# A macaron transformer block on eight cores: casts, bias adds, row loads, block lag and projection banks moved

## The chip, the cores and the metric

The kernel runs on all 8 cores of one Trainium2 chip. Each core computes one batch element of 2048 rows by itself; nothing is exchanged. The metric is the device time in microseconds (us) of the slowest core.

## The reference, cut

```python
def _layernorm(x, eps=1e-5): return (x - mean(x)) / sqrt(var(x) + eps)

def ffn(x):                       # DIM 1024, HIDDEN 3072, int32 weights / 127
    return (silu(x @ wg.T) * (x @ wu.T)) @ wd.T

def attn(x):                      # 16 heads of 64, 128 random features
    q, k, v = heads(x @ Wq) * s, heads(x @ Wk) * s, heads(x @ Wv)
    qp, kp = phi(q), phi(k)       # phi: exp(x @ omega.T - |x|^2/2 - rowmax) / sqrt(128) + 1e-6
    # causal linear attention: running sums of kp (x) v and of kp
    out = num / (den + 1e-6)
    h = inner_layernorm(x + out @ Wo, eps=1e6, gamma, beta)
    return relu(h @ W1 + b1) @ W2 + b2      # DFF 4096

x = x + 0.5 * ffn(_layernorm(x))
x = x + attn(_layernorm(x))
x = x + 0.5 * ffn(_layernorm(x))
```

The input is (8, 2048, 1024) float32, the weights are float32 and int32; the kernel multiplies in bfloat16.

## The kernel before

A core's 2048 rows are four blocks of 512 rows, `b` = 0 to 3. `x_tm` holds all rows in float32, rows on partitions, as 16 tiles `xt(t)` of 128 rows. A norm's output is transposed into `fmX`, `fmY` or `fmZ` (features on partitions) and multiplied by weights that stream through `ring`, eight slots of 512 KB in bfloat16. The order of all work is written out by hand, engine by engine, and kept together by semaphores; each engine runs its list strictly in order.

**First pass.** The first feed-forward of blocks 0 and 1 is interleaved. A slot of gate and up weights is loaded from int32 by a casting DMA that GpSimd (POOL) issues (`ring<-gu_i`, 1 MB read), used by a `pair` (16 matmuls of 128x512: gate, then up) for block 0 and, `LAG` slots later, by a pair for block 1, and stored as bfloat16 by SyncE (SP) for later use (`gu_b<-ring`). POOL reloads a slot when its second pair has run and its store has landed. SP also loads the rows of the blocks (`x_tm<-xin`). The down projection of both blocks (line 1049) follows. Blocks 2 and 3 run later with stored weights.

**Norms.** `dve_ln_stats` on VectorE (DVE), `pool_ln_rstd` on POOL, `dve_ln_xform` on DVE, then eight transposes on TensorE (PE) and a copy on ScalarE (ACT), or from the fifth norm on a DMA transpose issued by SP. A tick is a point at which the other work of a stage hands over to such side work (two of them to a pair).

**Attention.** `attn(b, ticks)` spreads 75 steps over the ticks of other work. Item `t` = `i` at step `s` = 2i: `pe_proj` (lines 457, 458) writes `P_PS`, DVE takes the row maximum (465), ACT the exponential (478), DVE scales (486); `pe_delta`, the transposes of the features (on PE in block 0, by `sp_ftr`, line 525, afterwards), `pe_scores` (555), `dve_mask`, `pe_out` (581, 586) and `dve_tail` (605) follow in later steps. `pool_state` (544) waits for `pe_out` of its item.

**The inner norm.** After attention of block b and `wo(b)`, DVE computes statistics and line 396 normalizes four tiles of 128x1024; SP transposes them by DMA into `c_buf` (406), ACT applies gamma and beta (416, eight instructions), and PE starts `w1(b)` (941). For block 0, `w1(0)` comes directly behind the key and value projections of block 1; for later blocks other work stands between.

**Other weights.** q, k, v, o, w1 and w2 are cast from float32 in DRAM by 48 DMAs (`cast_piece`, line 801, 1 MB read and 512 KB written each) that POOL issues between its other steps. POOL also adds the last bias `b2` to the rows (877, 128x1024 in float32), before `w2(b)`'s result is added.

## Time and profile before

| what | us |
|---|---|
| median of 3 runs (lowest, highest) | 1804.19 (1801.78, 2139.16) |
| the profiled execution's own time | 1808.77 |
| its span, first to last instruction of the slowest core | 1806.9 |
| spans of the eight cores | 1796.0 to 1806.9 |
| busy: PE, DVE, ACT, POOL | 1752.5, 781.8, 443.6, 185.8 |

The profile is of the slowest core (core 0). The highest of the three runs was disturbed. "SPq" and the like are the queue side of an engine, where DMAs are issued; an issue that lasts long means that the queue could not take it at once. "L907" is line 907 of the kernel before.

### The profile page before, as it was taken

To read this page: it belongs to the slowest core of one execution; us is meant where nothing else is said; L and a number is where in the kernel's file an instruction comes from. 1 tells how busy PE (TensorE), PEld (TensorE's weight loads), DVE (VectorE), ACT (ScalarE), POOL (GpSimd) and SP (SyncE) were. 2 spreads that over 40 slices of the span, in tenths; PEclk is the share of its full clock that TensorE was granted. 3 is DMA by queue.
4 is the path that set the end of the run, shared out by engine and by line. 5 is a ranking of instruction groups with operands and counts; after the bars stand their busy time and mean duration, and the time that the engine had idled before them with its cause. 6 is when DMAs were issued, how large, how long until landed. Compare 5 with 4: busy or idle time off the path is not lost.

```text
span 1806.9 us, 29620 instructions; the slowest of 8 cores (1796.0 to 1806.9 us)
## 1 busy us (share of the span) xinstructions
PE 1752.5 (97%) x9106; PEld 836.9 (46%) x9287; DVE 781.8 (43%) x1697; ACT 443.6 (25%) x983; POOL 185.8 (10%) x355
## 2 busy tenths in 40 slices
PE   7989999999999969999999999999999999999999
PEld 3434444444455424444444444444444444444444
DVE  5443215511687254656465433567543110431341
ACT  2121001202454125422332430233241130010110
POOL 3110101100011130103100000300001100000000
PEclk9999999999999989999999999999999999999999
DMA  8999999999878794877556675846566564544543
GB/s 163 202 244 198 192 187 180 200 217 187 217 168 199 170 202 141 171 175 189 170 150 173 177 212 186 203 138 173 172 193 196 169 176 152 171 160 155 200 153 105
DMA packets 198902, 324.56 MB, mean 180 GB/s; under 512 B 125792, under 2 KB 125920, under 8 KB 198752
## 3 DMA queue, kind: packets, MB, share of 16 engines
q1 hardware_dynamic: 185936, 277.49, 53.8%
q0 software_dynamic: 12240, 44.11, 17.4%
q8 instruction: 83, 1.36, 0.3%
q10 hardware_dynamic: 576, 1.05, 0.3%
q14 instruction: 67, 0.55, 0.1%
HBM read 311.12 MB, written 52.43 MB: 201 GB/s over the span
## 4 chain that ended last, share of the span: by engine, by line
PE 86%; DMA 7%; SPq 3%; DVE 2%; issue 1%; ACT 1%; POOL 0%; DVEq 0%; ACTq 0%; POOLq 0%
PE d_ps L907 31%; PE d_ps L964 30%; PE d_ps L941 17%; PE a_ps L1049 2%; PE d_ps L1049 2%; DMA gu_b<-ring 2%; DMA ring<-gu_i 2%; DMA ring<-gu_b 1%; SPq L406 1%; SPq L702 1%; DMA x_tm<-xin 1%; PE a_ps L457 1%; PE a_ps L555 1%; PE a_ps L458 1%; SPq L709 1%
## 5 line engine op out<-in xcount | busy, mean ns | idle before, releaser
L964 PE MATMUL d_ps<-ring,big 128*128 128x512 bf16 x2124 | 483.0, 380 | 2.8
L964 PEld LDWEIGHTS d_ps<-ring,big 128*128 128x128 bf16 x2176 | 207.5, 98 | 233.6 <-issue 2.4
L907 PE MATMUL d_ps<-fmX,ring 128*128 128x512 bf16 x1106 | 260.2, 382 | 16.8 <-DMA ring<-gu_i 13.0
L1113 ACT ACTIVATE th_t<-d_ps 128x512 f32<-128x512 f32 x192 | 114.9, 598 | 632.7 <-PE d_ps L907 631.1
L907 PE MATMUL d_ps<-fmZ,ring 128*128 128x512 bf16 x1124 | 253.5, 379 | 1.5
L1228 DVE SCALAR_TENSOR_TENSOR th_t<-th_t,d_ps 128x512 f32<-128x512 f32 x192 | 131.6, 686 | 219.8 <-ACT th_t L1113 219.4
L478 ACT ACTIVATE ftm<-a_ps,nmax 128x128 bf16<-128x128 f32 x512 | 145.9, 368 | 234.8 <-DVE nmax L465 229.1
L907 PEld LDWEIGHTS d_ps<-fmX,ring 128*128 128x128 bf16 x1136 | 107.9, 98 | 134.3 <-issue 20.8
L907 PE MATMUL d_ps<-fmY,ring 128*128 128x512 bf16 x751 | 168.6, 379 | 0.9
L907 PEld LDWEIGHTS d_ps<-fmZ,ring 128*128 128x128 bf16 x1152 | 110.6, 98 | 126.1
L941 PE MATMUL d_ps<-fmX,ring 128*128 128x512 bf16 x624 | 143.6, 383 | 15.8 <-ACT fmX L416 14.8
L941 PE MATMUL d_ps<-fmY,ring 128*128 128x512 bf16 x625 | 140.7, 379 | 0.8
L1233 DVE SCALAR_TENSOR_TENSOR big<-d_ps,th_t 128x512 bf16<-128x512 f32 x168 | 116.2, 692 | 48.9 <-PE d_ps L907 43.3
L465 DVE TENSOR_REDUCE nmax<-a_ps 128x4 f32<-128x512 f32 x128 | 88.1, 688 | 92.3 <-PE a_ps L458 91.4
L1145 ACT ACTIVATE big<-d_ps,b1c_s 128x512 bf16<-128x512 f32 x128 | 88.0, 690 | 142.9 <-PE d_ps L941 142.6
L907 PEld LDWEIGHTS d_ps<-fmY,ring 128*128 128x128 bf16 x768 | 75.1, 98 | 90.1
L544 POOL CAST sb<-Sf 128x130 bf16<-128x130 f32 x120 | 37.4, 311 | 685.0 <-PE a_ps L586 619.8
L941 PEld LDWEIGHTS d_ps<-fmX,ring 128*128 128x128 bf16 x640 | 61.4, 99 | 84.9 <-issue 17.2
L941 PEld LDWEIGHTS d_ps<-fmY,ring 128*128 128x128 bf16 x640 | 61.3, 98 | 70.1
L1136 ACT ACTIVATE qkv<-d_ps 128x512 bf16<-128x512 f32 x64 | 38.2, 597 | 213.2 <-PE d_ps L941 213.2
L1293 DVE SCALAR_TENSOR_TENSOR x_tm<-d_ps,x_tm 128x512 f32<-128x512 f32 x32 | 21.8, 690 | 137.2 <-PE d_ps L964 137.2
L1260 DVE SCALAR_TENSOR_TENSOR x_tm<-d_ps,x_tm 128x512 f32<-128x512 f32 x48 | 32.6, 689 | 111.3 <-PE d_ps L964 111.1
(89 smaller groups left out, 1402.0 us busy)
## 6 DMA issues: line engine op xcount, KB each, us to landing
ring<-gu_b SPq DMA_DIRECT2D x144, 512.0 KB, 4.4
ring<-w_b SPq DMA_DIRECT2D x128, 512.0 KB, 4.2
ring<-d_b SPq DMA_DIRECT2D x72, 512.0 KB, 4.3
w_b<-w_f POOLq DMA_DIRECT2D x32, 512.0 KB, 11.4
ring<-gu_i POOLq DMA_DIRECT2D x24, 512.0 KB, 13.5
gu_b<-ring SPq DMA_DIRECT2D x24, 512.0 KB, 20.3
ring<-q_b SPq DMA_DIRECT2D x16, 512.0 KB, 5.0
ring<-k_b SPq DMA_DIRECT2D x16, 512.0 KB, 3.8
```

What stands on the lines that cost most here:

```text
L465: e.tensor_reduce(nmax[:, (t % 2) * 4:(t % 2) * 4 + 4], P_PS[:, :].rearrange("p (a b) -> p a b", a=4), axis=AX.X, op=ALU.max, negate=True) ...
L478: r = e.activation(ftm[:, o + j * 128:o + (j + 1) * 128], P_PS[:, j * 128:(j + 1) * 128], AF.Exp, bias=nmax[:, (t % 2) * 4 + j:(t % 2) * 4 ...
L544: e.tensor_copy(state_of(sb, t), state_of(Sf, t)).then_inc(s_sb, 1)
L907: r = e.matmul(d_ps[bank][:, :], ring[:, so + g * 1024 + k * 128:so + g * 1024 + (k + 1) * 128], xT[:, k * 512:(k + 1) * 512], start=(k == ...
L941: r = e.matmul(d_ps[bank][:, :], ring[:, so + j * 1024 + k * 128: so + j * 1024 + (k + 1) * 128], xT[:, k * 512:(k + 1) * 512], start=(k = ...
L964: r = e.matmul(d_ps[t][:, :], lhs[:, o:o + 128], ring[:, so + i * 512:so + (i + 1) * 512], start=(s == 0 and i == 0), stop=(s == n_slots - ...
L1049: r = e.matmul(acc[:, :], (big, qkv)[t // 4][:, o:o + 128], ring[:, so + i * 512:so + (i + 1) * 512], start=(s == 0 and i == 0), stop=(s = ...
L1113: e.activation(th_t[:, (n % 2) * 512:(n % 2 + 1) * 512], d_ps[2 * (n % 2)][:, :], AF.Tanh, scale=TANH_SC).then_inc(s_tanh, 1)
L1136: e.activation(qkv[:, o + i * 512:o + (i + 1) * 512], d_ps[i % 4][:, :], AF.Identity, scale=SCALE_QK).then_inc(s_qke, 1)
L1145: e.activation(big[:, f * 512:(f + 1) * 512], d_ps[f % 4][:, :], AF.Relu, bias=b1c[:, f:f + 1]).then_inc(s_relu, 1)
L1228: e.scalar_tensor_tensor(th_t[:, o:o + 512], th_t[:, o:o + 512], 1.0, d_ps[2 * (n % 2)][:, :], ALU.add, ALU.mult).then_inc(s_gm, 1)
L1233: e.scalar_tensor_tensor(dst, d_ps[2 * (n % 2) + 1][:, :], H_SC, th_t[:, o:o + 512], ALU.mult, ALU.mult).then_inc(s_h, 1)
```

## The change

Six edits, all in the order of work or in buffers; nothing is computed differently.

- `LAG` is 1 instead of 4: the second block's pair for a slot comes one slot after the first block's. Its norm no longer runs on ticks 2 to 5 but at once, before the second pair; 16 matmuls on zeros stand ahead of it on PE. The rows of block 1 are asked for when those of block 0 are there, and slots 1 and up after row tile 5 has landed.
- The rows of blocks 2 and 3 come one tile at a time with the stores of slots 10 to 13 and 25 to 28, not four at a time ahead of slots 5 and 7. Block 2's norm sits on ticks from 48, not 24.
- Six early casts of the first pass are spaced differently (same number).
- Casts in attention 0 come every 5 steps up to step 61 (13 of them), not every 7 (11); four come in attention 1; the four beside `wo(0)` and the two ahead of the bias adds are gone.
- The bias adds of blocks 0 to 2 move into the next block's attention, steps 8, 16, 24 and 32.
- From attention 1 on, odd items project into `T_PS`, and `pe_proj` waits for the exponential of the item before last.

```diff
-LAG = 4
+LAG = 1
...
+        def p_of(t):
+            return T_PS if t >= FX and t % 2 else P_PS
         def pe_proj(e, t):
...
-            if t > 0:
+            if t > FX:
+                e.wait_ge(s_exp, t - 1)
+            elif t > 0:
                 e.wait_ge(s_exp, t)
-            e.matmul(P_PS[:, 0:256], q_of(t), omT[:, :], start=True, stop=True)
+            ps = p_of(t)
+            e.matmul(ps[:, 0:256], q_of(t), omT[:, :], start=True, stop=True)
...
+        def pool_b2(e, b, j):
+            e.wait_ge(s_b2r, 16)
+            e.wait_ge(s_y, 8 * (b + 1))
+            e.tensor_tensor(xt(4 * b + j), xt(4 * b + j), b2r[:, :],
+                            op=ALU.add).then_inc(s_b2x, 1)
         def pool_attn(e, b):
             for s in range(NSTEP):
                 i = s // 2
                 if s % 2 == 0 and 0 <= i - 5 < 32 and (b < 3 or i - 5 < 24):
                     pool_state(e, 32 * b + i - 5)
-                if b == 0 and s % 7 == 1:
+                if (b == 0 and s % 5 == 1 and s < 62) or (b == 1 and s % 5 == 1 and s < 20):
                     cast_piece(e)
+                if b > 0 and s in (8, 16, 24, 32):
+                    pool_b2(e, b - 1, s // 8 - 1)
...
-            e.wait_ge(s_lc[0], 16)
+            e.wait_ge(s_x[3], 32)
             for t in range(4, 8):
                 e.dma_start(xt(t), xin[t * 128:(t + 1) * 128, :]).then_inc(s_x[t], 16)
             for n in range(SL_GU2):
-                if n in (5, 7):
-                    for t in range(4 * (n // 2), 4 * (n // 2) + 4):
-                        e.dma_start(xt(t), xin[t * 128:(t + 1) * 128, :]).then_inc(s_x[t], 16)
-                if n == 12:
+                if 10 <= n < 14 or 25 <= n < 29:
+                    t = n - 2 if n < 14 else n - 13
+                    e.dma_start(xt(t), xin[t * 128:(t + 1) * 128, :]).then_inc(s_x[t], 16)
+                if n == 15:
                     e.dma_start(b2r[:, :], b2r_in).then_inc(s_b2r, 16)
...
-            e.dma_start(slot(1), slots[1][0], max_dma_last_dim=8192).then_inc(s_lc[1], 16)
             pool_ln_rstd(e, LN1, 0, 2)
             pool_ln_rstd(e, LN1, 0, 3)
+            e.wait_ge(s_x[5], 16)
+            e.dma_start(slot(1), slots[1][0], max_dma_last_dim=8192).then_inc(s_lc[1], 16)
...
             for b in range(NB):
                 pool_attn(e, b)
-                if b == 0:
-                    for i in range(N_O):
-                        e.wait_ge(s_wo, 4 * i + 1)
-                        cast_piece(e)
...
-                if b == 0:
-                    cast_piece(e)
-                    cast_piece(e)
-                e.wait_ge(s_b2r, 16)
-                e.wait_ge(s_y, 8 * (b + 1))
-                for j in range(4):
-                    e.tensor_tensor(xt(4 * b + j), xt(4 * b + j), b2r[:, :],
-                                    op=ALU.add).then_inc(s_b2x, 1)
+            for j in range(4):
+                pool_b2(e, 3, j)
...
             def first(k):
-                pe_ln_tick(e, LN1, 1, k, 2, 1, 1)
-                pe_ln_tick(e, LN1, 2, k, 24, 6, 5)
+                if k == 1:
+                    busy(16)
+                    for j in range(4):
+                        pe_ln_transpose(e, LN1, 1, j, j)
+                        if j < 3:
+                            busy(3)
+                pe_ln_tick(e, LN1, 2, k, 48, 8, 5)
```

PE at the start, before. Line 922 is the first pair, 907 the later pairs, 345 the transposes of a norm (`fmX` is block 0, `fmY` block 1), 1008 matmuls on zeros.

```order
L922 MATMUL d_ps<-fmX,ring 128x256 x32
L907 MATMUL d_ps<-fmX,ring 128x512 x24
L345 MATMUL a_ps<-ident,lntm 128x128 x8
L907 MATMUL d_ps<-fmX,ring 128x512 x8
L345 MATMUL a_ps<-ident,lntm 128x128 x8
L907 MATMUL d_ps<-fmX,ring 128x512 x8
L345 MATMUL a_ps<-ident,lntm 128x128 x8
L907 MATMUL d_ps<-fmX,ring 128x512 x8
L345 MATMUL a_ps<-ident,lntm 128x128 x8
L907 MATMUL d_ps<-fmX,ring 128x512 x16
L907 MATMUL d_ps<-fmY,ring 128x512 x16
```

PE at the same place in the changed kernel, where 927 is the first pair, 912 the later pairs and 1013 the matmuls on zeros.

```order
L927 MATMUL d_ps<-fmX,ring 128x256 x32
L1013 MATMUL d_ps<-zero 128x512 x16
L345 MATMUL a_ps<-ident,lntm 128x128 x8
L1013 MATMUL d_ps<-zero 128x512 x3
L345 MATMUL a_ps<-ident,lntm 128x128 x8
L1013 MATMUL d_ps<-zero 128x512 x3
L345 MATMUL a_ps<-ident,lntm 128x128 x8
L1013 MATMUL d_ps<-zero 128x512 x3
L345 MATMUL a_ps<-ident,lntm 128x128 x8
L912 MATMUL d_ps<-fmX,ring 128x512 x16
L912 MATMUL d_ps<-fmY,ring 128x512 x16
```

The four transposes, which stood between the second and the fifth pair, now stand ahead of the second, and the blocks alternate from there on.

POOL around the end of attention 0 and the start of attention 1, before: 801 is a cast, 286 and 289 the reciprocal deviations of the inner norm, 877 the bias adds, 544 a state copy that waits for PE.

```order
L544 CAST sb<-Sf 128x2x65
L801 DMA w_b<-w_f 128x2048 x4
L286 TENSOR_SCALAR veps<-mv 128x1
L289 TENSOR_TENSOR rstd<-veps,phalf 128x1
L286 TENSOR_SCALAR veps<-mv 128x1
L289 TENSOR_TENSOR rstd<-veps,phalf 128x1
L286 TENSOR_SCALAR veps<-mv 128x1
L289 TENSOR_TENSOR rstd<-veps,phalf 128x1
L286 TENSOR_SCALAR veps<-mv 128x1
L289 TENSOR_TENSOR rstd<-veps,phalf 128x1
L801 DMA w_b<-w_f 128x2048 x2
L877 TENSOR_TENSOR x_tm<-x_tm,b2r_s 128x1024 x4
```

The same in the changed kernel, from the last reciprocal deviation of that norm on: 819 is a cast, 685 a bias add, 552 the state copy.

```order
L289 TENSOR_TENSOR rstd<-veps,phalf 128x1
L819 DMA w_b<-w_f 128x2048 x2
L685 TENSOR_TENSOR x_tm<-x_tm,b2r_s 128x1024
L552 CAST sb<-Sf 128x2x65
L819 DMA w_b<-w_f 128x2048
L552 CAST sb<-Sf 128x2x65 x3
L819 DMA w_b<-w_f 128x2048
L685 TENSOR_TENSOR x_tm<-x_tm,b2r_s 128x1024
```

Four casts ahead of the norm are gone. Two casts (steps 1 and 6) and one add (step 8) come ahead of the first state copy, which is the first entry of attention 1 that waits for PE; the other two casts and three adds come behind state copies.

## Rows read from the trace of the kernel before

**Rows 1.** Cores: span and mean granted TensorE clock of the slowest.

```profile
core 0: 1806.9 us, clock 0.992
```

**Rows 2.** Waits of PE, whole span: us in total, times, longest.

```profile
PE d_ps L941 <- ACT fmX L416: 14.8, 1, 14.8
PE d_ps L907 <- DMA ring<-gu_i: 13.0, 5, 4.4
PE a_ps L457 <- ACT ftm L478: 3.7, 7, 1.2
...
PE a_ps L581 <- DVE aotm L605: 1.8, 1, 1.8
```

**Rows 3.** Timeline of the start: start us, us, what.

```profile
13.49 0.67 DVE L279 BATCH_NORM_STATS2 bst<-x_tm 128x6 f32<-128x512 f32 x1
...
16.19 2.95 SPq L698 DMA_DIRECT2D x_tm<-xin  x4
...
22.00 3.40 PE L907 MATMUL d_ps<-fmX,ring 128*128 128x512 bf16 x15
...
23.35 0.68 DVE L279 BATCH_NORM_STATS2 bst<-x_tm 128x6 f32<-128x512 f32 x1
...
25.48 0.57 POOL L289 TENSOR_TENSOR rstd<-veps,phalf 128x1 f32<-128x1 f32 x1
...
32.83 0.69 DVE L279 BATCH_NORM_STATS2 bst<-x_tm 128x6 f32<-128x512 f32 x1
```

**Rows 4.** The chain that ended last, in order of time, first 206 us.

```profile
6.59 9.53 DMA ring<-gu_i
...
137.22 10.74 PE d_ps L907 x49
...
205.37 3.45 PE d_ps L1049 x16
```

**Rows 5.** Timeline of PE near 125 us.

```profile
125.78 5.18 PE L907 MATMUL d_ps<-fmX,ring 128*128 128x512 bf16 x16 [4.45 <-DMA ring<-gu_i]
```

**Rows 6.** Line 702, the rows of blocks 2 and 3 (eight DMAs).

```profile
DMA to landing us min/median/max: 27.1/42.5/48.4
```

**Rows 7.** Timeline of the inner norm of block 0.

```profile
642.10 12.87 DVE L396 TENSOR_SCALAR big<-big,mv,rstd 128x1024 bf16<-128x1024 f32 x4
643.02 20.65 SPq L406 DMA_TRANSPOSE fmX<-big  x2
643.99 1.14 POOL L801 DMA_DIRECT2D w_b<-w_f  x2
645.15 9.26 POOL L877 TENSOR_TENSOR x_tm<-x_tm,b2r_s 128x1024 f32<-128x1024 f32 x4
...
648.80 13.98 PE L964 MATMUL d_ps<-ring,fmY 128*128 128x512 bf16 x63
...
664.39 4.95 SPq L406 DMA_TRANSPOSE fmX<-big  x2
...
671.51 5.74 ACT L416 ACTIVATE fmX<-fmX,gbc_s 128x512 bf16<-128x512 bf16 x8 [21.85 <-DMA fmX<-big]
...
677.61 3.57 PE L941 MATMUL d_ps<-fmX,ring 128*128 128x512 bf16 x8 [14.83 <-ACT fmX L416]
```

**Rows 8.** Line 396, the transforms of the inner norms of blocks 0 to 2: duration ns min/median/max.

```profile
L396 DVE TENSOR_SCALAR big<-big,mv,rstd x12: 792/806/10489, 642.1 to 1160.9; 128x1024 bf16<-128x1024 f32 x12
```

**Rows 9.** Timeline of the inner norm of block 1, DVE and ACT.

```profile
852.00 4.99 DVE L396 TENSOR_SCALAR big<-big,mv,rstd 128x1024 bf16<-128x1024 f32 x4
...
863.96 5.75 ACT L416 ACTIVATE fmZ<-fmZ,gbc_s 128x512 bf16<-128x512 bf16 x8 [5.22 <-DMA fmZ<-big]
```

**Rows 10.** Line 326, DMA transposes of a norm in attention 0, casts beside them.

```profile
DMA to landing us min/median/max: 6.1/6.8/9.2
```

**Rows 11.** Timeline of attention 1: the first feature transpose, and the first scores that read it.

```profile
684.30 1.20 SPq L525 DMA_TRANSPOSE ffm<-ftm  x1
...
696.55 0.28 PE L555 MATMUL a_ps<-ffm 128*128 128x128 bf16 x2
```

More of the change, by code:

```diff
@@ L454, in pe_proj @@
                 e.wait_ge(s_om, 16)
-            if t > 0:
+            if t > FX:
+                e.wait_ge(s_exp, t - 1)
+            elif t > 0:
                 e.wait_ge(s_exp, t)
-            e.matmul(P_PS[:, 0:256], q_of(t), omT[:, :], start=True, stop=True)
-            e.matmul(P_PS[:, 256:512], k_of(t), omT[:, :], start=True,
+            ps = p_of(t)
+            e.matmul(ps[:, 0:256], q_of(t), omT[:, :], start=True, stop=True)
+            e.matmul(ps[:, 256:512], k_of(t), omT[:, :], start=True,
                      stop=True).then_inc(s_pk, 1)
@@ L465, in dve_rowmax @@
             e.tensor_reduce(nmax[:, (t % 2) * 4:(t % 2) * 4 + 4],
-                            P_PS[:, :].rearrange("p (a b) -> p a b", a=4),
+                            p_of(t)[:, :].rearrange("p (a b) -> p a b", a=4),
                             axis=AX.X, op=ALU.max, negate=True).then_inc(s_rm, 1)
@@ L478, in act_exp @@
                 r = e.activation(ftm[:, o + j * 128:o + (j + 1) * 128],
-                                 P_PS[:, j * 128:(j + 1) * 128], AF.Exp,
+                                 p_of(t)[:, j * 128:(j + 1) * 128], AF.Exp,
                                  bias=nmax[:, (t % 2) * 4 + j:(t % 2) * 4 + j + 1])
@@ L815, in pool_program @@
                             ALU.mult, ALU.mult).then_inc(s_nmr, 1)
-            e.dma_start(slot(1), slots[1][0], max_dma_last_dim=8192).then_inc(s_lc[1], 16)
             pool_ln_rstd(e, LN1, 0, 2)
             pool_ln_rstd(e, LN1, 0, 3)
-            e.dma_start(slot(2), slots[2][0], max_dma_last_dim=8192).then_inc(s_lc[2], 16)
+            e.wait_ge(s_x[5], 16)
+            e.dma_start(slot(1), slots[1][0], max_dma_last_dim=8192).then_inc(s_lc[1], 16)
             pool_ln_rstd(e, LN1, 1, 0)
             pool_ln_rstd(e, LN1, 1, 1)
-            e.wait_ge(s_x[6], 16)
-            e.dma_start(slot(3), slots[3][0], max_dma_last_dim=8192).then_inc(s_lc[3], 16)
+            e.dma_start(slot(2), slots[2][0], max_dma_last_dim=8192).then_inc(s_lc[2], 16)
             pool_ln_rstd(e, LN1, 1, 2)
             pool_ln_rstd(e, LN1, 1, 3)
-            for n in range(4, RING):
+            for n in range(3, RING):
                 e.dma_start(slot(n), slots[n][0], max_dma_last_dim=8192).then_inc(s_lc[n], 16)
@@ L829, in pool_program @@
             for n in range(RING, SL_GU2):
-                if n in (12, 13, 15, 16):
-                    pool_ln_rstd(e, LN1, 2, (12, 13, 15, 16).index(n))
+                if n in (20, 22, 24, 26):
+                    pool_ln_rstd(e, LN1, 2, (n - 20) // 2)
                 e.wait_ge(slots[n - RING][1], slots[n - RING][2])
@@ L836, in pool_program @@
                             max_dma_last_dim=8192).then_inc(s_lc[n % RING], 16)
-                if n % 5 == 0:
+                if n in (17, 20, 23, 29, 32, 35):
                     cast_piece(e)
@@ L1165, in first @@
             def first(k):
-                act_ln_tick(e, LN1, 1, k, 2, 1, 1)
-                act_ln_tick(e, LN1, 2, k, 24, 6, 5)
+                if k == 1:
+                    for j in range(4):
+                        act_ln_evict(e, LN1, 1, j, j)
+                act_ln_tick(e, LN1, 2, k, 48, 8, 5)
             side = Ticks(first)
@@ L1309, in first @@
             def first(k):
-                dve_ln_tick(e, LN1, 1, k, 2, 1, 1)
-                dve_ln_tick(e, LN1, 2, k, 24, 6, 5)
+                if k == 0:
+                    for j in range(4):
+                        dve_ln_stats(e, LN1, 1, j)
+                        if j > 0:
+                            dve_ln_xform(e, LN1, 1, j - 1)
+                    dve_ln_xform(e, LN1, 1, 3)
+                dve_ln_tick(e, LN1, 2, k, 48, 8, 5)
             side = Ticks(first)
```

## Prediction

> **What bounds the kernel now.** I read the cores first: the slowest ran at 0.992 of full clock [rows 1] and the eight spans lie within 11 us, so no die was disturbed. The table of times says that PE does matmuls for 1752.5 of 1806.9 us; a change that removes none can win only in the 54 us that are left, and where PE ran at its lower clock. The list of PE's waits says which these are [rows 2]: one of 14.8 us for the inner norm of block 0, 13.0 us for weight slots in the first pass, 3.7 us in seven waits for the exponential, 1.8 us for an output of attention. The rest is short gaps. The reader is to see that each edit touches one of these four; I take them in the order of time.
>
> **A. First pass (lag 1, rows later, casts respaced).** PE began the down projection at 205.37 [rows 4]. The second of the 48 pairs began at 22.00 [rows 3], and a pair of 16 matmuls takes 3.45 (the down projection's 16 do, and 49 matmuls take 10.74 [rows 4]), so 47 pairs are 162.2 us; the four transposes of block 2's norm between them add about 1.8. That is the same afterwards. What changes is when it starts and what waits stand in it. The rows of block 1 were asked for at 16.19, behind slot 0, and the last was first used at 32.83, 16.6 us later, with two slots loading beside them [rows 3]. Now they are asked for when tile 3 is in, about 13.3 (its statistics ran at 13.49 [rows 3]), with little beside them. At 16.6 us they come at 29.9; I take 12 us, so 25.3. From the start of a tile's statistics to its reciprocal deviation takes 25.48 + 0.57 - 23.35 = 2.7 us [rows 3]; transform and transposes add some 1.5. So PE's transposes end at 29.6 (34.2 at the late end). Slot 1 is asked for when tile 5 is in, about 20 to 22, and slot 0 took 9.53 [rows 4]: 29.5 to 31.5. PE restarts at 31, pays about 1.7 us of lower clock after its idle (16 matmuls took 5.18 instead of 3.45 after such a gap [rows 5]) and ends at 31 + 162.2 + 1.8 + 1.7 = 196.7, 8.7 us earlier. Ends: 11.7 with the rows at once, 5.5 with them at 29.9. In this the wait near 121 us, 4.45 [rows 5] and a shorter one behind it, is taken as gone: SP had asked for eight row tiles ahead of the stores of slots 5 and 7; they took 27.1 to 48.4 us to land [rows 6], and the stores, which POOL needs before it can reload, queued with them. Now these 4 MB come later, and a slot is needed about 12 us later (two slots' time, since four slots are no longer used at one pair each; slot k at 27 + 6.9k, by two pairs of 3.45). I take **-8**.
>
> **B. Inner norm of block 0 (fewer casts, fewer adds).** A transform takes 0.8 us [rows 8], yet the four that began at 642.10 took 12.87, one of them 10.49 [rows 7, 8]: POOL issued two casts at 643.99 and added from 645.15 to 654.41, and the third transform came through then. SP's first two transposes needed 20.65 us to be issued, to 663.67, and the last two began at 664.39 [rows 7]: they sat behind weight loads that shared the DMA engines with six casts. PE was free at 648.80 + 13.98 = 662.8 and began at 677.61, after a wait of 14.83; its first 8 matmuls took 3.57 instead of 1.75 [rows 7]. The gap cost 14.8 + 1.8 = 16.6 us. The order of the changed kernel shows that two casts and one add still stand right there, since nothing ahead of them waits for PE. So the third transform waits for one add, 645.15 + 2.3 = 647.5, the fourth is done at 649.1, and its transpose is issued behind it. Beside single casts such a transpose landed after 6.1 to 9.2 us, median 6.8 [rows 10]: 656.0; ACT's 5.74 [rows 7] gives 661.8, just ahead of 662.8. Block 1, with no cast near, took 863.96 - 852.00 = 12.0 us from the first transform to ACT [rows 9], which gives 654.1 and 659.8. With 9.2 us PE waits 1.5. If the wait for landing stays at half of ACT's 21.85 [rows 7], 11 more than nothing, PE waits 5 to 7 and pays for the clock. I take a rest of 1.5, near the upper landing: **-15**, ends -7.5 and -16.6.
>
> A rule speaks to the adds that move. The Trainium skill, page "SBUF — State Buffer", section "SBUF: two separate sides", says that VectorE and GpSimd share one port pair under an exclusive lock that is held for a whole instruction. Block 0's row, one transform held over four adds, is more than the rule allows; the four transforms of block 1 in 4.99 us are about what one add costs by it. By the rule each moved add holds one VectorE instruction for up to 2.3 us, nine of them 21 us, if nothing covers it; by block 0's row it would hold until POOL pauses, about 3 us where a deviation follows.
>
> **C. Two projection banks.** The seven waits of 3.7 us [rows 2] are for the exponential of the item just before; waiting for the one before that gives a whole item of time, against waits of 1.2 at most, and nothing else is asked of that wait. The 1.8 us for line 605 hangs on VectorE and may stay or go. Ends -3.7 and -5.5 and the clock behind it, some -7; I take **-4**.
>
> **D. What is added.** (1) Bias adds of 2.3 us (9.26 for four [rows 7]); three in each of attentions 1 to 3 stand behind state copies and so run beside the items. Each may hold VectorE; an item takes a quarter of the 12.2 us from the first transpose to a little after the scores, or 3.7 with its lead [rows 11], so 2.3 is covered by an item's slack. Uncovered it is 21 us, but PE's waits there, seven of half a microsecond, were for a chain that two banks loosen, so I end at +5. (2) Two casts at steps 11 and 16 of attention 1. Behind them on the DMA engines are one feature transpose per item; SP issued the first at 684.30 and PE used it at 696.55 [rows 11], 12.2 us later, against landings of up to 9.2 beside a cast [rows 10]: hidden by that lead, and if it were gone 9.2 each. (3) POOL's deviation for the next norm at step 25 stands behind an add, and VectorE wants it two steps later: a hold of about 1 us. (4) Two casts more in attention 0, where PE waits for nothing but a first slot. The adds are due only at the end of w2, long after. Sum of D: **+1**, ends 0 and +6.
>
> **Sum.** -8 - 15 - 4 + 1 = -26. From the profiled execution's 1808.77 (a span of 1806.9 and 1.9 around it) that is 1782.8; it lay 4.6 above the median of 1804.19, so the median comes to **1778**. The slowest core sets the time; A is smaller on cores that waited less for slots, B and C hold on all.
>
> **Rivals.**
> 1. The first pass stalls again. Stores begin when slot 4 is in, some 43 us; a store and a reload at one to two times slot 0's 9.53 [rows 4] each put the request for row tile 8 between 62 and 81. VectorE wants it in order at tick 48, about 31 + 23 x 3.45 = 110, with PE's banks behind it. The old median landing of 42.5 [rows 6] gives up to 123: a stall of 13, A becomes +5, the time 1791. For it: these landings. Against: eight tiles were asked for at once, now one per store.
> 2. The norm still waits: two casts and the queued loads hold the transposes, B is -7.5 and the time 1785. The skill's page "DMA: Bandwidth & Descriptors", section "SWDGE vs HWDGE vs iDMA", has each DMA engine take turns between the casts' queue and SP's; by that two casts slow a transpose as six do, only for a third as long.
> 3. Slower: the casts of attention 1 hold SP as the norm's first two transposes were held, 20.65 / 2 = 10.3 us each [rows 7]. An item then loses 10.3 - 3.7 = 6.6 us once 12.2 of lead are used. Eight such give 53 - 12 = 41, and 1819; it decides from six on. Against: six casts made that hold, and two last a third as long.
> 4. The change does less than it says: the bytes of slots and rows are the same, so the waits come back elsewhere, but for C: 1800.
> 5. Better: no wait at the norm, line 605's gone, rows early: -11.7 - 16.6 - 7 + 0 = -35, or 1769.
>
> **How the numbers follow.** Forecast (1770 to 1785) 0.63, stall 0.13, norm 0.1, slower 0.03, nothing gained 0.04, better 0.07. The range 1768 to 1794 takes in the first three and most of the last. 2%, about what a measurement of this kernel can tell from no change, is 36 us, or 1768: just beyond the sum of the good ends, so faster 0.08; slower by 2% is 1840, beyond rival 3: 0.01.
>
> **What would show it.** PE's wait for ACT's scaled norm of block 0 is under 3 us and the clock stays full there; the four transforms take under 8 us; the down projection begins near 197, with one wait near 26 to 31 and none near 121; no wait for the exponential. I am wrong if VectorE waits for row tile 8, if PE waits for feature transposes in attention 1, or if the norm's transposes still take over 10 us to be issued.

## The result, and the profile after

The changed kernel took 1795.57 us (median; lowest 1790.48), the kernel before 1804.19 on the same chip: a ratio of 0.9954, 95% interval 0.9938 to 0.9971. It is faster, by 8.6 us, where 26 were forecast and 10 were the least that the range allowed. The profiled execution took 1797.32 us; its slowest core is core 1.

Cores of the changed kernel, span and mean granted TensorE clock:

```profile
core 0: 1788.5 us, clock 0.997
core 1: 1795.7 us, clock 0.996
...
core 3: 1781.7 us, clock 0.999
```

The spans still differ by 14 us although all cores run the same program, so something that varies from core to core is left. The waits of PE on core 1 (us in total, times, longest) answer to [rows 2]:

```profile
PE d_ps L946 <- ACT fmX L416: 10.8, 1, 10.8
PE a_ps L589 <- DVE aotm L613: 5.2, 7, 2.3
PE d_ps L912 <- DMA ring<-gu_b: 3.9, 2, 2.2
...
PE a_ps L563 <- DMA ffm<-ftm: 1.2, 1, 1.2
```

Three things are to be seen. The 13.0 us for slots of the first pass are gone. The wait for the inner norm of block 0 (line 946, 941 before) is 10.8 us instead of 14.8. The wait for the exponential is gone, but line 589 (581 before) now waits seven times for DVE's scaled output instead of once. The 3.9 us for stored weights (`gu_b`) lie in attention 0.

The start of the first pass, timeline of core 1 (start us, us, what), answers to [rows 3]:

```profile
12.02 2.72 SPq L715 DMA_DIRECT2D x_tm<-xin  x4
...
17.35 0.69 DVE L279 BATCH_NORM_STATS2 bst<-x_tm 128x6 f32<-128x512 f32 x1 [0.57 <-DMA x_tm<-xin]
...
19.55 0.63 POOL L837 DMA_DIRECT2D ring<-gu_i  x1 [3.76 <-DMA x_tm<-xin]
...
28.74 0.61 PE L345 MATMUL a_ps<-ident,lntm 128*128 128x128 bf16 x8 [0.61 <-DVE lntm L313]
...
29.18 3.62 PE L912 MATMUL d_ps<-fmX,ring 128*128 128x512 bf16 x16
```

And its chain of work, down to the first matmuls of the down projection, answers to [rows 4]:

```profile
29.35 91.51 PE d_ps L912 x424
...
193.44 3.45 PE d_ps L1059 x16
```

From 29.35 on the chain is PE alone for 91.5 us and, but for the four transposes of block 2's norm, on to 193.44: no slot is waited for.

The inner norm of block 0, timeline of core 1, answers to [rows 7]:

```profile
631.95 5.97 DVE L396 TENSOR_SCALAR big<-big,mv,rstd 128x1024 bf16<-128x1024 f32 x4
...
632.88 12.67 SPq L406 DMA_TRANSPOSE fmX<-big  x2
...
633.84 1.14 POOL L819 DMA_DIRECT2D w_b<-w_f  x2
635.00 2.36 POOL L685 TENSOR_TENSOR x_tm<-x_tm,b2r_s 128x1024 f32<-128x1024 f32 x1
...
638.66 13.98 PE L969 MATMUL d_ps<-ring,fmY 128*128 128x512 bf16 x64
...
646.25 8.78 SPq L406 DMA_TRANSPOSE fmX<-big  x2
...
657.29 5.74 ACT L416 ACTIVATE fmX<-fmX,gbc_s 128x512 bf16<-128x512 bf16 x8 [17.77 <-DMA fmX<-big]
...
663.39 3.57 PE L946 MATMUL d_ps<-fmX,ring 128*128 128x512 bf16 x8 [10.76 <-ACT fmX L416]
```

The transforms are fast now (5.97 instead of 12.87), yet SP needed 12.67 us to issue two transposes that take some 1.2 us each elsewhere, and 8.78 for the other two. Core 1 is the worst core here: over the eight, the four issues take 16.1 us (13.3 to 21.3) instead of 23.4, and the first two of them 6.1 (3.0 to 12.6) instead of 18.3. ACT began 19.4 us after the last transform (15.4 as the mean of the cores); 6.8 to 9.2 had been forecast. The eight matmuls still took 3.57 us: PE's granted clock was 0.63 between 654 and 668 us, where it had idled.

One core is not enough where the cores differ, so here is the whole program by stage, as the mean of the eight cores. Each stage runs from one eviction by ACT or DVE to another (an eviction is the copy of a finished PSUM bank). The norm's gap is the time from the last eviction of the value projection to the first of w1; where PE waits for nothing it is 1.7.

| stage | before | after | difference |
|---|---|---|---|
| start to the 48th pair of the first pass | 201.9 (196.2 to 206.4) | 192.2 (191.6 to 193.1) | -9.7 |
| attention 0, from the 73rd to the 96th pair | 96.3 (94.8 to 98.9) | 96.8 (94.8 to 99.1) | +0.5 |
| gap at the inner norm of block 0 | 16.3 | 10.3 (8.4 to 14.3) | -6.0 |
| attention 1, w1(0) and w2(0) | 133.9 (133.1 to 135.8) | 135.2 (133.4 to 137.1) | +1.3 |
| attention 3, from its first pair to the end of its down projection | 136.8 (all cores) | 137.7 (137.6 to 137.8) | +0.9 |
| mean span | 1800.8 | 1787.9 | -12.9 |

All other stages agree within 0.1 us. Attention 2, from its first pair to the end of w2(1), is one of them: it takes 249.4 us on every core of both kernels, though the changed one has four bias adds in it. Attention 3 is the same to 0.2 us on every core, so a difference there tells most; attentions 0 and 1 scatter by 3 to 4 us from core to core. In attention 0 this goes with waits for stored weights: in the changed kernel the three cores that have none take 94.8. The slowest cores of the two profiles, core 0 before and core 1 after, give -11.9 in the first row (-0.9 of it up to the end of the first pair), then +1.8, -4.1, +2.2 and +0.8, or -11.2 us of span. The slowest core of the changed kernel is the one with the longest gap at the norm.

### The profile page after: what moved, and what is told of

It reads as the page before. It is cut to its first block, busy times and chain, and to the rows that moved or that the text cites. A ratio compares the mean times of both kernels' runs of the same rounds, so it can differ in the third digit from the quotient of the medians.

```text
span 1795.7 us, 29867 instructions; the slowest of 8 cores (1781.7 to 1795.7 us)
## 1 busy us (share of the span) xinstructions
PE 1764.9 (98%) x9312; PEld 839.6 (47%) x9312; DVE 782.0 (44%) x1697; ACT 444.2 (25%) x983; POOL 184.4 (10%) x355
## 4 chain that ended last, share of the span: by engine, by line
PE 93%; DMA 3%; DVE 1%; SPq 1%; issue 1%; ACT 0%; POOL 0%; DVEq 0%; ACTq 0%; POOLq 0%
PE d_ps L912 36%; PE d_ps L969 30%; PE d_ps L946 17%; PE a_ps L1059 2%; PE d_ps L1059 2%; DMA ring<-gu_b 2%; SPq L406 1%; DMA x_tm<-xin 1%; PE a_ps L563 1%; PE a_ps L465 1%; PE a_ps L466 1%; DMA ffm<-ftm 1%; PE a_ps L589 0%; PE a_ps L517 0%; PE a_ps L594 0%
## 5 line engine op out<-in xcount | busy, mean ns | idle before, releaser
L969 PE MATMUL d_ps<-ring,big 128*128 128x512 bf16 x2176 | 488.1, 380 | 0.0
L946 PE MATMUL d_ps<-fmX,ring 128*128 128x512 bf16 x640 | 145.4, 382 | 10.8 <-ACT fmX L416 10.8
L494 DVE TENSOR_SCALAR ftm<-ftm 128x512 bf16<-128x512 bf16 x128 | 44.8, 350 | 93.6 <-ACT ftm L486 93.6
L1305 DVE SCALAR_TENSOR_TENSOR x_tm<-d_ps,x_tm 128x512 f32<-128x512 f32 x32 | 21.8, 689 | 136.8 <-PE d_ps L969 136.8
## 6 DMA issues: line engine op xcount, KB each, us to landing
w_b<-w_f POOLq DMA_DIRECT2D x32, 512.0 KB, 10.8
```

Of the source, the lines that this page charges most:

```text
L494: e.tensor_scalar(ftm[:, o:o + 512], ftm[:, o:o + 512], INV_SQM, EPS_F, ALU.mult, ALU.add).then_inc(s_feat, 1)
L946: r = e.matmul(d_ps[bank][:, :], ring[:, so + j * 1024 + k * 128: so + j * 1024 + (k + 1) * 128], xT[:, k * 512:(k + 1) * 512], start=(k = ...
L969: r = e.matmul(d_ps[t][:, :], lhs[:, o:o + 128], ring[:, so + i * 512:so + (i + 1) * 512], start=(s == 0 and i == 0), stop=(s == n_slots - ...
```

## The experiments

The theory after the result: the two casts that POOL issues right at the norm (steps 1 and 6 of attention 1) keep SP's transposes from being issued and landing, and this is the whole rest of the gap. The rivals: the bias adds hold VectorE or the norm in some other way; the ring's weight loads do it; the new waits at line 589 cost what the banks won. The first four ran on one chip, where the kernel before took 1803.11 us, the last four on another with 1808.71, so ratios are to be compared, not times. Stage numbers are again means of the eight cores.

**Casts and adds both later.** The four casts and the four adds of attention 1 come behind the first state copy, which waits for PE.

```diff
-(b == 1 and s % 5 == 1 and s < 20)
+(b == 1 and s in (11, 16, 21, 26))
-if b > 0 and s in (8, 16, 24, 32):
+if b > 0 and s in (12, 20, 28, 36):
```

> The changed kernel, with the first casts and the first bias add of each attention moved behind state copies: casts of attention 1 at steps 11, 16, 21, 26 instead of 1, 6, 11, 16, adds at 12, 20, 28, 36 instead of 8, 16, 24, 32. So nothing of either kind is left beside the inner norm of block 0. In the changed kernel the mean over cores from the last value eviction to the first w1 eviction is 10.3 us, against 16.3 before; a stage change without any wait takes 1.8. Theory N (the two casts and the one add that were not held back keep the norm late): that time falls to 2 to 4 us and the kernel gains 5 to 8 us, about 1789. Rival L (the transposes queue behind the key, value and w1 loads anyway): it stays at 8 to 10 us and the time within 2 us of the changed kernel. A third, that four casts inside attention 1 hold its feature transposes: the norm is early but attention 1 loses 3 us or more over the changed kernel's 135.3 us (mean from first w1 eviction to last w2 eviction; 133.9 before).

Measured: 1792.39 us, ratio 0.9933 (0.9913 to 0.9952). The gap is 1.7 on every core, so all that was left of it went, 8.6 us. But attention 1 rose to 138.4 (136.3 to 143.2), and attention 3, where only the adds' steps differ, from 137.7 to 138.8 (138.7 to 138.9). On the slowest core, core 4, line 589 waits 11 times instead of 7, and the wait for a feature transpose is 3.3 us instead of 1.2. So the steps at which the adds stand matter by 1.1 us in attention 3; part D below shows what they hold.

This is also the one kernel without any add beside the norm, and core 4 shows what its four transforms take then, 0.8 us each:

```profile
632.49 3.20 DVE L396 TENSOR_SCALAR big<-big,mv,rstd 128x1024 bf16<-128x1024 f32 x4
```

**Only the casts later.** The adds stay at 8, 16, 24 and 32, so one of them still runs beside the norm's transforms.

```diff
-(b == 1 and s % 5 == 1 and s < 20)
+(b == 1 and s in (11, 16, 21, 26))
```

> As the run with both moved, but only the casts are: the one add at step 8 stays beside the inner norm. Theory N by way of the DMA engines: the norm is as early as with both moved, 2 to 4 us from the last value eviction to the first w1 eviction, since one add costs a transform only some 2 us and there are 3 us to spare. Rival: the lock between VectorE and GpSimd is what counts, and it is half way, 6 to 8 us.

Measured: 1789.73 us, ratio 0.9916 (0.9897 to 0.9935); gap 1.7, attention 1 135.2, mean span 1780.0, 7.9 less than the changed kernel's. The timeline of its slowest core, core 6, at the norm:

```profile
632.30 5.00 DVE L396 TENSOR_SCALAR big<-big,mv,rstd 128x1024 bf16<-128x1024 f32 x4
...
633.23 3.46 SPq L406 DMA_TRANSPOSE fmX<-big  x2
634.22 2.53 POOL L685 TENSOR_TENSOR x_tm<-x_tm,b2r_s 128x1024 f32<-128x1024 f32 x1
...
637.41 3.92 SPq L406 DMA_TRANSPOSE fmX<-big  x2
...
643.46 5.75 ACT L416 ACTIVATE fmX<-fmX,gbc_s 128x512 bf16<-128x512 bf16 x8 [3.59 <-DMA fmX<-big]
...
652.83 1.89 PE L946 MATMUL d_ps<-fmX,ring 128*128 128x512 bf16 x8
```

The only thing changed is where the casts stand. The four issues take 7.4 us (6.3 as the mean of the cores, against 16.1), ACT begins 6.2 us after the last transform instead of 19.4, and PE's eight matmuls take 1.89 at full clock with no wait in front of them. The ring's loads are there as before, so they alone don't make the gap. Attention 1, with its casts at the same steps as in the first experiment, is 3.2 us shorter than there: that rise belonged to the adds' steps.

**Block 0's adds back at the end of attention 0.** This also sets the two early casts behind 9.9 us of adds on POOL.

```diff
-if b > 0 and s in (8, 16, 24, 32):
+if b > 1 and s in (8, 16, 24, 32):
...
+                if b == 0:
+                    for j in range(4):
+                        pool_b2(e, 0, j)
```

> The changed kernel with the four bias adds of block 0 back at the end of attention 0, beside the inner norm, and out of attention 1 (the adds of blocks 1 and 2 stay where the change put them). If the four adds were a cause of the late norm of their own, the transforms take about 13 us again instead of 5 to 6 and the time from the last value eviction to the first w1 eviction is 14 us or more (16.3 before). If the casts set it, since SP's first two transposes hold the queue until after the transforms are done, it stays within 1.5 us of 10.3 and the kernel's time is the same. Attention 1 without its adds: 134 to 135.3 us from first w1 to last w2 eviction, so they cost 0 to 1.

Measured: 1783.5 us, ratio 0.9895 (0.9875 to 0.9914), the fastest kernel of this study, 19.6 us below the kernel before beside it. Gap 1.7, attention 1 134.5 (133.2 to 136.4). The slowest core, core 2, at the norm:

```profile
631.19 5.00 DVE L396 TENSOR_SCALAR big<-big,mv,rstd 128x1024 bf16<-128x1024 f32 x4
632.12 3.02 SPq L406 DMA_TRANSPOSE fmX<-big  x2
633.10 9.90 POOL L685 TENSOR_TENSOR x_tm<-x_tm,b2r_s 128x1024 f32<-128x1024 f32 x4
...
635.85 3.60 SPq L406 DMA_TRANSPOSE fmX<-big  x2
...
641.56 5.75 ACT L416 ACTIVATE fmX<-fmX,gbc_s 128x512 bf16<-128x512 bf16 x8 [2.80 <-DMA fmX<-big]
...
642.95 1.17 POOL L819 DMA_DIRECT2D w_b<-w_f  x2
```

Four adds run beside the four transforms, and these take 5.00 us, as beside the single add of the second experiment; the 4.99 of [rows 9] had block 1's adds beside them too. Beside no add they take 3.20, as the first experiment shows. The difference is the fourth transform: 2.61 us, until just after the add that is running has ended, instead of 0.81. So adds do hold VectorE, by one transform and 1.8 us, and four cost no more here than one; PE does not feel it, as the gap is 1.7 with and without. The 10.49 us transform of [rows 8], which is the fourth (the prediction calls it the third), lasts over two casts and all four adds. No kernel without casts in front of the adds has such a one, so the adds alone don't make it; why the casts do is not shown. The casts are issued at 642.95, when the transposes have landed. The gap closed here because of that by-product, which the expectation had not reckoned with, and not because of the adds.

**One projection bank.**

```diff
-            return T_PS if t >= FX and t % 2 else P_PS
+            return P_PS
...
-            if t > FX:
-                e.wait_ge(s_exp, t - 1)
-            elif t > 0:
+            if t > 0:
                 e.wait_ge(s_exp, t)
```

> The changed kernel with one projection bank again and the old wait for the exponential. Theory T: the 75 steps of attention 1 are laid on 68 ticks, so seven ticks hold two steps and TensorE waits once in each, seven times, whichever wait comes first: with one bank for the exponential (3.7 us in seven, and 1.8 for the scaled output), with two banks for the scaled output (5.2 us in seven). Then one bank gives 135.3 within 0.7 us from first w1 to last w2 eviction, with the seven waits back at the projection, and the same time. My prediction's view: two banks gain 3 to 5 us that were lost again to the adds and casts in attention 1; then this run is 3 to 5 us slower than the changed kernel.

Measured: 1796.46 us, ratio 0.9969 (0.9952 to 0.9986); attention 1 136.9 (133.9 to 139.9) against 135.2, attention 3 139.2 (139.1 to 139.3) against 137.7. PE's waits on its slowest core, core 6 (its lines stand two lower from here on: 463 is the projection, 587 the output):

```profile
PE d_ps L944 <- ACT fmX L416: 7.4, 1, 7.4
PE a_ps L463 <- ACT ftm L484: 5.3, 8, 1.3
...
PE a_ps L587 <- DVE aotm L611: 2.6, 3, 1.9
```

With one bank PE waits eight times for the exponential and three times for the output, 7.9 us; with two it waits for the output alone, seven times and 5.2. The second bank moves part of the wait to the next link of the item's chain. It is worth 1.5 us in attention 3, on every core, and 1.6 in attention 1, where the scatter is larger. Attention 3 took 136.8 with one bank and no adds inside (the kernel before, and the last two experiments), so the four adds cost 2.4 there, 0.6 each, with no cast near. In attention 2 the same four adds cost nothing with one bank either: 249.4 us, as in all ten kernels.

**72 ticks for attention 1, with two banks and with one.** The 75 steps of attention 1 are spread over 68 ticks, so seven ticks carry two steps, and PE waits about as often there (five of the seven waits for the output on core 1).

```diff
-WINDOW = ((74, 84), (68, 136), ...
+WINDOW = ((74, 84), (72, 136), ...
```

> The changed kernel (two banks) with attention 1 laid on 72 ticks of the other work instead of 68, so that three ticks instead of seven hold two of its 75 steps. Theory T (TensorE waits once in each tick that holds two steps): the waits for the scaled output fall from seven to about three or four, the largest (2.3 us, in the seventh) among those that may stay, and the time from first w1 to last w2 eviction falls by 1 to 3 us from 135.3, of which up to 1 comes back as the last steps move into the next query projection. Rival: the waits come from the bias adds and casts in attention 1; then nothing moves by more than 0.7 us.

> The changed kernel with one projection bank and attention 1 on 72 ticks. Theory T: with three double ticks the waits for the exponential fall from seven or eight (4 to 5 us) to three or four, and the second bank is worth less than the 1.6 us between 136.9 and 135.3 that it showed on 68 ticks: within 0.8 us of the two-bank kernel on 72 ticks. Rival: the waits for the exponential come from a short item everywhere, and two banks keep 1.6 us or more.

Measured with two banks: 1799.33 us, ratio 0.9943 (0.9925 to 0.9962). Attention 1 fell by 5.0 us to 130.2. Of this 2.8 is idle time of PE (6.0 before, 3.2 now, as means); in the rest, some of its work has left the stage. For its last items now run into what comes next: the stage from the first eviction of block 2's query projection to the last of wo(1) took 33.6 instead of 26.6. The slowest core, core 4:

```profile
814.57 1.20 SPq L624 DMA_TRANSPOSE fmZ<-aotm  x1
...
818.02 15.66 PE L969 MATMUL d_ps<-ring,fmZ 128*128 128x512 bf16 x64 [4.52 <-DMA fmZ<-aotm]
```

The transpose of the last output is issued at 814.57, and wo(1) waits 4.52 us for it and then pays 1.7 of lower clock (15.66 instead of 13.98). Measured with one bank: 1801.64 us, ratio 0.9958 (0.9944 to 0.9972), attention 1 130.3. On 72 ticks the second bank is worth 0.1 us in the stage, where cores scatter by 3 to 4, and PE's idle time fell by 3.4 us with one bank too (7.4 to 4.0). So in attention 1 the waits hang on the double ticks, as the pair shows, but spreading the steps farther only moves the cost behind the attention.

**The kernel before with only the casts moved.** One bank, lag 4, adds at the end of attention 0; the casts as in the second experiment.

```diff
-if b == 0 and s % 7 == 1:
+if (b == 0 and s % 5 == 1 and s < 62) or (b == 1 and s in (11, 16, 21, 26)):
...
-                    for i in range(N_O):
-                        e.wait_ge(s_wo, 4 * i + 1)
-                        cast_piece(e)
...
-                    cast_piece(e)
-                    cast_piece(e)
```

> The kernel before with the casts alone moved: 13 in attention 0 (every fifth step up to 61) and four in attention 1 at steps 11, 16, 21 and 26, behind state copies; none beside wo(0) or ahead of the inner norm. All four bias adds stay beside the norm; lag, rows and the single bank are as before. Theory N: the whole 14.6 us between 16.3 and 1.7 us (last value eviction to first w1 eviction) is gained by this alone, less up to 2 in attention 1: mean span 13 to 15 us under 1800.8, and the time near 1791. Rival: the four adds keep the norm late when they start at once behind the statistics, and it gains under 10.

Measured: 1797.84 us, ratio 0.9941 (0.9918 to 0.9964). The gap fell from 16.3 to 1.7: the whole norm is won by the casts alone. But attention 1 rose from 133.9 to 140.9. The slowest core, core 1, inside it:

```profile
700.58 11.87 SPq L525 DMA_TRANSPOSE ffm<-ftm  x2
701.06 0.52 POOL L801 DMA_DIRECT2D w_b<-w_f  x1
...
705.48 1.14 ACT L478 ACTIVATE ftm<-a_ps,nmax 128x128 bf16<-128x128 f32 x4 [6.49 <-DMA ffm<-ftm]
706.76 0.37 PE L457 MATMUL a_ps<-omT,qkv 128*128 128x256 bf16 x1 [4.09 <-ACT ftm L478]
```

A cast issued half a microsecond into a feature transpose held SP for 11.87 us over two transposes; the exponential waited 6.49 us for the buffer that they read, and PE waited 4.09 for the exponential. Rival 3 of the prediction is real, at 7 us instead of 41. In the changed kernel, core 1, where a cast is issued at 699.0, the same takes this form:

```profile
704.82 7.92 SPq L533 DMA_TRANSPOSE ffm<-ftm  x2
...
708.29 1.14 ACT L486 ACTIVATE ftm<-a_ps,nmax 128x128 bf16<-128x128 f32 x4 [5.05 <-DMA ffm<-ftm]
708.45 0.27 PE L563 MATMUL a_ps<-ffm 128*128 128x128 bf16 x2 [1.23 <-DMA ffm<-ftm]
```

ACT waits 5.05 us, but PE only 1.23, since with two banks its projection is not tied to the exponential just before. The second experiment has its casts at the same four steps as this kernel and two banks, and its attention 1 is 135.2, not 140.9. That speaks for a second bank that is worth up to 5.7 us where a cast meets a transpose. It isn't shown: the two kernels differ in the adds and the first pass too, and the holds here were longer.

**The kernel before with only the first pass of the change.** Lag 1, the row loads, the slots' waits, the norm of blocks 1 and 2 and the six respaced casts.

```diff
-LAG = 4
+LAG = 1
...
+                if 10 <= n < 14 or 25 <= n < 29:
+                    t = n - 2 if n < 14 else n - 13
+                    e.dma_start(xt(t), xin[t * 128:(t + 1) * 128, :]).then_inc(s_x[t], 16)
```

> The kernel before with the edits of the first pass alone: lag 1, block 1's norm at once, rows of blocks 2 and 3 later, slots behind tile 5, the early casts respaced. Theory: these make the whole gain of the first pass, so that its 48th pair's tanh starts at 192 us on every core (before 201.9 as a mean, 196.2 to 206.4), and nothing later changes but that the norm of block 0 still costs 16 us: mean span 9 to 11 us under 1800.8. Rival: part of that is given back at the norm, whose casts fall differently; then less than 7.

Measured: 1803.49 us, ratio 0.9973 (0.9955 to 0.9992). The first pass ended at 192.4 on the mean (191.4 to 193.4), so the whole of that gain belongs to these edits. The mean span fell by 4.6 us only, to 1796.2. Of the 4.9 that are missing, 2.4 lie in the stage of q, k and v, which took 42.1 us instead of 39.7; all of that is on cores 4 and 5, with 50.4 and 48.0. The rest lies in attention 0 (1.3), the gap (0.5) and attention 1 (0.7), where cores scatter by more than this. Core 4, the slowest:

```profile
437.95 5.30 PE L964 MATMUL d_ps<-ring,fmY 128*128 128x512 bf16 x16 [2.42 <-DMA ring<-v_b]
...
451.33 5.30 PE L964 MATMUL d_ps<-ring,fmY 128*128 128x512 bf16 x16 [3.23 <-DMA ring<-v_b]
```

Slots of the value weights came late there, three times for 6.9 us in all. No core of the changed kernel shows this: its stage is 39.7. But two cores of the kernel with 72 ticks and one bank do (45.4 and 41.1), so it comes and goes with the same first pass. What makes it come was not tried.

## Why the prediction was wrong, by its own steps

**A, first pass: right in the mechanism, too small.** Forecast -8; measured -9.7 on the mean of the cores and -11.9 from the slowest core's 205.37 [rows 4] to 193.44. The rows of block 1 landed 5.2 to 8.0 us after their request; 12 was taken, from a landing in which two slots loaded beside them. So PE restarted at 29.18, not 31. The 1.7 us of lower clock behind the idle time didn't come: the second pair took 3.62 us, with 16 matmuls on zeros and three after each of the first three transposes standing ahead of it. The two terms, 1.8 and 1.7, make up the 3.3 us between 196.7 and 193.44, to 0.2. The slot waits near 121 us were gone, as taken. The rows of blocks 2 and 3 took 18.9 us in the median instead of 42.5, and VectorE waited for none, so rival 1 did not happen. How much of it is the lag and how much the later rows stays open: the two were not separated.

**B, inner norm: the step that failed.** Forecast -15, measured -6.0 on the mean and -4.1 between the slowest cores. Its first half held: the transforms took 5.97 us. What failed is "Beside single casts such a transpose landed after 6.1 to 9.2 us, median 6.8" and the rest of 1.5 us taken from it. That row was of attention 0, where one cast at a time stood beside one transpose. Here two casts were issued one behind the other within a microsecond of the first transpose, with ring loads in SP's queue between the transposes. Both issue and landing stretched: 21.5 us for four issues on core 1, 16.1 as the mean. This is the mechanism of rival 2, which was priced at -7.5 with a chance of 0.1; it came at -6.0. The prediction had the right row for it, the 20.65 us of two issues [rows 7], but left it out of B's sum, and in rivals 2 and 3 took two casts to hold a third as long as six. That does not hold for what ACT waits for. From the first transpose's issue to the last one's landing it is 26.4 us with six casts, 20.3 with two and 9.5 with none, as means of the cores: two casts keep 10.8 of the 16.9 us, or 64%. (On every core at least two of the six, issued 20 and 17 us ahead of the first transpose, had landed before it, so at most four stood beside it; two of four is nearer to the 64%.) The first two issues alone fell more, from 18.3 to 6.1 us (2.8 with none); the hold moved to the last two. A second point failed with it: "B and C hold on all" cores. The gap varied from 8.4 to 14.3 us. The first three experiments and the one on the kernel before show the cause, each closing the gap to 1.7 by taking the casts out of that place and nothing else that they share. The three other kernels that keep two casts there, the fourth experiment and both with 72 ticks, have gaps of 9.4 to 10.9. The experiments without casts there also show what B was worth when done fully: 14.6.

The forecast also named a rule of the Trainium skill, page "SBUF — State Buffer", section "SBUF: two separate sides", by which each add can hold a VectorE instruction that needs the port pair they share. The traces agree where no cast is near: the fourth transform takes 2.61 us beside adds and 0.81 with none, and the scaling of part D 2.29 instead of 0.28. They differ from it in [rows 8], 10.49 us over four adds, as the prediction noted.

**C, two banks: nearly right in size, by luck in part, half right in mechanism.** Forecast -4; the fourth experiment gives -1.5 in attention 3 and -1.6 in attention 1, -3.2 together before rounding. The forecast came from the waits of the kernel before, of which 3.4 us lie in attention 1 and only 0.3 in attention 3; the 1.5 us there exist only beside the adds that the change itself put in. The waits for the exponential are gone, as said, but the line that "may stay or go" grew: line 581, now 589, went from one wait of 1.8 us to seven of 5.2. On 72 ticks instead of 68 the second bank is worth 0.1 in attention 1. In that attention the wait belongs to the double tick more than to the bank: the item's chain gets less room there, and whichever link comes last waits.

**D, what is added: too small.** Forecast +1, ends 0 and +6. C and D together are +2.7 (attentions 0, 1 and 3), so D is +5.9 with C's -3.2 taken out. The clean part is attention 3: +2.4 for four adds, three of which stand behind state copies and were costed at nothing: "so 2.3 is covered by an item's slack". That step failed. The changed kernel's core 1 in attention 3:

```profile
1211.64 2.34 POOL L685 TENSOR_TENSOR x_tm<-x_tm,b2r_s 128x1024 f32<-128x1024 f32 x1
1211.85 2.29 DVE L494 TENSOR_SCALAR ftm<-ftm 128x512 bf16<-128x512 bf16 x1
...
1215.42 0.19 PE L589 MATMUL a_ps<-qkv,amT 128*128 128x65 bf16 x1 [0.33 <-DVE aotm L613]
...
1217.37 0.28 DVE L494 TENSOR_SCALAR ftm<-ftm 128x512 bf16<-128x512 bf16 x1
```

The add holds DVE's scaling of the features (line 494, 486 before) until it ends: 2.29 us instead of 0.28, with everything behind it on DVE late, down to the output that PE waits for. In the kernels without adds inside no scaling of attentions 2 and 3 takes over 0.3 us. In the changed kernel three are held in attention 3, 4.9 us in all as the mean of the cores. Holds of this size bring the stage 2.4 us with one bank, of which 1.4 is idle time of PE and 1.0 busy time, and 0.9 with two banks. Two are held in attention 2, 2.4 us in all, and nothing comes through. The 75 steps lie on 138 ticks in attention 2 and on 96 in attention 3, so the slack that the forecast counted on is there in the one and not in the other. In the first experiment, with the adds at other steps, the holds are 6.2 us in attention 3 and 6.0 in attention 1, against 0.4 there in the second, and the stages are 1.1 and 3.2 longer.

The remainder, +3.0 in attention 1 with its casts and adds, lies within a scatter of 3 us by core and isn't divided. The adds are the smaller part if anything, as they hold 0.8 us of scaling there: with the adds of block 0 out of it the stage was 134.5, with only the casts later 135.2. Attention 0 gave 95.7 to 97.9 in kernels that do nearly the same there, so its +0.5 is no finding.

**The sum.** -9.7, -6.0 and +2.7 are the -12.9 of the mean span, but for rounding. The sum was -26: A gave 1.7 more, B 9 less, C 0.8 less, and D cost 4.9 more. From there to the -8.6 of the median more is lost: the norm's gap varies from 8.4 to 14.3 us by core, and the slowest core sets the time. In the second and third experiment, without casts at the norm, the spans lie within 7.7 and 4.5 us instead of 14. It is this last loss that carried the time out of the range. Taken from the median before, the -12.9 gives 1791.3, inside the upper end of 1794; the measured 1795.57 lies beyond it, because the sum took each term as the same on all cores and the gap at the norm was not.

Of its four signs three came: transforms under 8 us, down projection near 197 or earlier, no wait for the exponential. The wait at the norm was to be under 3 us, at full clock, and was 10.8. Of its three warnings two came: the norm's transposes took over 10 us to be issued, and PE waited once for a feature transpose in attention 1, 1.2 us on core 1.

Three things were not tried, and stay open: the row loads as before with a lag of one pair; all casts inside attention 0, with none in attention 1; and two banks without any adds inside the attentions.

## What to carry to other kernels

A hardware DMA transpose that PE will wait for should not have a casting DMA issued in the microseconds around it; put the cast behind an instruction that waits for the consumer, or behind work of that length on its own queue. Don't scale a queue's hold by the number of transfers that caused it (here two casts of six kept two thirds of it), and count those that are still in flight: take the full price as the range's end. An add on GpSimd can hold a VectorE instruction until it ends; what this costs depends on the room that the items have there, from nothing in attention 2 to 0.6 us an add in attention 3, so price it stage by stage. When a wait hangs on how an instruction list is spread over ticks, a second buffer moves it to the next link of the chain; look at which link has the least room before pricing the buffer at the whole wait.

## What the runs showed of the hardware

- Issue of one DMA transpose by SP took 1.2 us alone and, with one or two 1 MB casts on POOL's queue beside it, up to 11.3 us (changed kernel, norm of block 0), its landing 2.6 us in the median and up to 9.7 (feature transposes) or 18.8 (norm). The Trainium skill, page "Advanced Engine Details and Errata", section "X-Bar Transpose (TRN2)", has transposes as fast as regular DMAs. By the time to landing the traces agree: a ring load asked for 0.9 us before the norm's first transpose in the kernel before landed after 21.6 us, the transpose after 21.7, and without casts, in the second experiment, loads took 4.4 to 4.6 and the norm's transposes 4.1 to 5.1. So the casts slow both.
- An add of 128x1024 in float32 on GpSimd (2.3 to 2.8 us) held a VectorE instruction that reads and writes SBUF until just after the add's end: a transform of 128x1024 took 2.61 us instead of 0.81, a scaling of 128x512 in bfloat16 2.29 instead of 0.28. VectorE instructions that read PSUM ran beside adds at their usual length (line 473 in 0.69 us, line 573 in 0.41, beside the add at 699.5 of the changed kernel). With two casts issued on GpSimd in front of four adds, one transform took 10.49 us and outlasted them all.
- With 10.8 us of idle time at the norm PE's mean granted clock was 0.63 from 654 to 668 us, and the eight matmuls behind it took 3.57 us instead of 1.89. After the wait for the rows at the start, with 25 matmuls on zeros in it, 16 took 3.62, which is full speed.
